# Expert attention: when GpSimd's ten bias additions run beside VectorE's gate computation

### What is the reference?

```python
gate = softmax(relu(x @ Wg1 + bg1) @ Wg2 + bg2)       # 1250 x 3
top_w, top_i = top_k(gate, 2);  top_w = softmax(top_w)
q, k = x @ Wqk + bqk                                  # three experts, 256 wide
for e in range(3):
    ve = x @ Wv[e] + bv[e]
    # e == 0: q goes through a convolution over the sequence
    att = causal_softmax(qe @ ke.T / 16)
    ys.append(att @ ve)
w_e = sum(one_hot(top_i, 3) * top_w[..., None])       # weight of each expert, 0 if not chosen
out = X + (ys * w_e) @ Wp + bp
```

### What was edited?

GpSimd waits on a new semaphore before its first bias addition. The gate's last operation on VectorE raises it; VectorE waits for it in the place of the chain's own semaphore. No work is added or taken away.

```diff
@@ semaphores
-        wg1_loaded, bg1_loaded, g2_done = sem("wg1_loaded"), sem("bg1_loaded"), sem("g2_done")
+        wg1_loaded, bg1_loaded, g2_done, gate_done = sem("wg1_loaded"), sem("bg1_loaded"), sem("g2_done"), sem("gate_done")
@@ GpSimd
             for n in range(2, 7):
                 split_tile(n)
             pool.wait_ge(loaded, 16 * 7)
+            pool.wait_ge(gate_done, 1)
             for t in range(T):
                 nc.gpsimd.tensor_tensor(X[:, t, :], X[:, t, :], bp[:], ALU.add).then_inc(biased, 1)
             for n in range(7, E_ATT * WT):
                 split_tile(n)
@@ VectorE, gate()
                 link(nc.vector.reciprocal(mg[:], mg[:]))
-                link(nc.vector.tensor_tensor(we[:], we[:], each(mg[:]), ALU.mult))
+                nc.vector.tensor_tensor(we[:], we[:], each(mg[:]), ALU.mult).then_inc(gate_done, 1)
+                dve.wait_ge(gate_done, 1)
```

### Where does the old version spend its time?

The page is one execution under the profiler, slowest core; times in us unless marked ns, Lnnn a source line. Parts: engine busy times, 40 slices in busy tenths (PEclk is TensorE's granted clock), DMA queues, the critical chain, the costliest instruction groups (busy, mean ns, idle before and its releaser), DMA issues. The chain is left out here.

```text
span 1679.3 us, 24756 instructions
## 1 busy us (share of the span) xinstructions
PE 1428.9 (85%) x8462; PEld 1106.4 (66%) x8463; DVE 1031.3 (61%) x1866; ACT 555.0 (33%) x1276; POOL 199.5 (12%) x324
## 2 busy tenths in 40 slices
PE   4898988999497389538888869999979799999997
PEld 3677776856243255338777845555558798999997
DVE  7688886267411569999999945612236563364254
ACT  4688881004410441025555531300022131232132
POOL 0222220400200000000000032000025112111200
PEclk8899998999699579869999979999979899999999
DMA  5000001133699514002121021000030001000011
GB/s 157 1 0 0 0 0 57 47 132 95 220 372 363 167 48 105 30 1 61 32 59 32 1 81 30 1 0 0 0 78 29 10 20 31 27 20 11 28 47 47
DMA packets 78374, 102.47 MB, mean 61 GB/s; under 512 B 33898, under 2 KB 58599, under 8 KB 77167
## 3 DMA queue, kind: packets, MB, share of 16 engines
q1 hardware_dynamic: 76242, 93.14, 18.4%
q0 software_dynamic: 1280, 6.29, 1.1%
q10 hardware_dynamic: 770, 1.92, 0.4%
HBM read 90.33 MB, written 11.01 MB: 60 GB/s over the span
## 5 line engine op out<-in xcount | busy, mean ns | idle before, releaser
L1564 PE MATMUL ps<-B,gat_room 125*125 125x97 f32 x1600 | 195.1, 278 | 76.4 <-DVE gat_room L1524 76.4
L1564 PEld LDWEIGHTS ps<-B,gat_room 125*125 125x125 f32 x1600 | 182.3, 190 | 89.6 <-DVE gat_room L1524 87.2
L554 PE MATMUL ps<-gat_room,expert_w 125*128 125x250 bf16 x1600 | 182.4, 272 | 21.7 <-ACT expert_w L588 21.7
L554 PEld LDWEIGHTS ps<-gat_room,expert_w 125*128 125x128 bf16 x1600 | 152.8, 98 | 46.0 <-ACT expert_w L588 29.7
L1317 DVE CUSTOM_DVE_ANT_0 g_junk<-g_srow,MN 125x1250 bf16<-125x1250 f32 x90 | 138.0, 1533 | 21.2 <-DMA g_srow<-ald 18.1
L588 ACT ACTIVATE expert_w<-expert_w,g_act_edges 125x128 bf16<-125x128 bf16 x400 | 127.7, 390 | 41.0 <-DVE expert_w L513 41.0
L1519 ACT ACTIVATE gat_room<-gat_room,g_scol 125x1250 f32<-125x1250 f32 x80 | 106.9, 1338 | 103.2 <-DVE gat_room L1513 103.2
L1513 DVE SCALAR_TENSOR_TENSOR gat_room<-g_ab,g_scol 125x1250 f32<-125x1250 f32 x80 | 121.0, 1514 | 2.2 <-PE ps L1564 1.6
L1524 DVE SCALAR_TENSOR_TENSOR gat_room<-gat_room,CT 125x1250 f32<-125x1250 f32 x80 | 116.6, 1458 | 1.4 <-ACT gat_room L1519 1.3
L1506 PE MATMUL ps<-gat_room,A 128*125 128x384 f32 x240 | 80.3, 499 | 0.0
L1506 PE MATMUL ps<-gat_room,B 128*125 128x384 f32 x240 | 79.4, 494 | 0.0
(11 more groups left out here) (366 smaller groups left out, 2873.2 us busy)
## 6 DMA issues: line engine op xcount, KB each, us to landing
expert_w<-in_L_ffn_wi_dram SPq DMA_DIRECT2D x10, 1152.0 KB, 9.5
g_ab<-abd SPq DMA_DIRECT2D x9, 1093.8 KB
arena<-in_L_ffn_wo_dram SPq DMA_DIRECT2D x8, 1152.0 KB, 13.1
gat_room<-in_L_ffn_wi_dram SPq DMA_DIRECT2D x6, 1152.0 KB, 13.0
expert_w<-in_L_ffn_wo_dram SPq DMA_DIRECT2D x6, 1152.0 KB, 13.9
g_srow<-ald SPq DMA_DIRECT2D x9, 546.9 KB
A<-in_L_gnn_W_dram SPq DMA_DIRECT2D x12, 384.0 KB, 5.4
gat_room<-in_L_gnn_W_dram SPq DMA_DIRECT2D x4, 1152.0 KB, 12.1
```

Source lines behind the costliest of these rows:

```text
L554: last = nc.tensor.matmul(sums[:, off:off + T * WIN], A[:, h, i, g, :], G[:, h, g, :], start=False, stop=True, skip_group_check=True)
L1564: last = nc.tensor.matmul(ps[:NT, bank, at:at + C + 1], P[:, i % PR, t * NT:(t + 1) * NT], hx[:, s, h, :], start=(s == 0 and t % GO == 0), ...
```

### What were the times without the change?

| | before |
|---|---|
| median of 3 runs | 1682.17 us (1680.19 to 1684.34) |
| profiled execution | 1680.54 us |
| its span | 1679.3 us |
| PE busy | 1428.9 us (85%) |
| DVE busy | 1031.3 us (61%) |
| ACT busy | 555.0 us (33%) |
| POOL busy | 199.5 us (12%) |

### What did the forecast say?

TensorE was taken as the limit except for its 12.1 us wait before the first scores. Wait 12.1 plus clock echo 3.3, about 15.4 us, less 1 us lost, gives 14.4 us: 1667.8 us, 8 times in 10 between 1663.0 and 1673.5.

### Did it help?

The kernel now needs 0.84% less time.

The changed kernel takes 1665.73 us (median of 5 runs, 1663.27 to 1667.99) against 1680.19 us for the kernel before in the same comparison: a ratio of 0.9916, 95% interval 0.9902 to 0.993. By the ratio that is 14.1 us less (11.8 to 16.5), by the two medians 14.5 us, where 14.4 us were forecast. The profiled execution took 1667.39 us, its span is 1666.2 us.

What follows compares the result with a forecast made beforehand.

Steps and rivals of the forecast that it cites:

- TensorE's wait of 12.1 us goes as a whole: Before TensorE's first scores: the gate ends before TensorE's other work does at 1299, so the whole 12.1 us goes.
- The low clock behind the pause, 3.3 us: In the 11 us behind TensorE's pause: the granted clock of 0.70 goes with the pause, saving 3.3 us.
- The gate ends at 1292.6 us: VectorE's gate, with the additions moved out from under it, should end near 1292.6 instead of 1309.3.
- The working given, 3.2 us for 19 us: In the gate: 15 selecting operations at a spacing of about 0.21 us need 3.2 us instead of 19.
- About 1 us is given back: Up to the first output scaling: no slack after the additions, VectorE's maxima operations slowed; 1 us taken as lost.
- The way to the other side: Additions slow low halves, maxima and first scaling like the gate; TensorE waits there, its clock falls, time 1684 us.

### Why was the prediction right?

The lengths here run from the gate's first operation to VectorE's first addition of an output product to `X`: 47.33 us before, 32.92 us after. The low halves are what VectorE makes behind the gate for TensorE's scores, and the maxima are those of the softmax over the scores.

The main cause: in the kernel before, each small operation of the gate with two inputs in SBUF, and the tensor-scalar ones of ten columns too, waited for the whole bias addition that GpSimd was running, so that an operation of 0.17 us took 1.77 us. That made the gate 23.8 us long instead of 7.1 us, and TensorE stood still for 12.1 us behind it. That it is the length of the running GpSimd instruction that is paid was shown by cutting each addition into four in its old place: the operations came every 0.56 us, TensorE's wait fell to 0.9 us, and the kernel took 0.991 of its former time (0.9887 to 0.9933), the same as with the change (0.9916). That it is the reading was shown by fills that read nothing in the place of the additions: 0.17 us for the two-input operations, and a ratio of 0.9905, while a cast that reads and is about as short as a fill held such an operation for 0.73 us.

Point by point:

- **TensorE's wait of 12.1 us goes as a whole.** Right. In the changed kernel the gate is through 6.4 us before TensorE comes to its first score (1293.72 and 1300.14), the low halves 3 us before it, and there is no wait. How near the edge that is was shown by releasing the additions five operations before the end of the selection: 2.8 us of wait came back and the length was 3.7 us more than in the changed kernel.
- **The low clock behind the pause, 3.3 us.** Right in kind, 0.3 us too large. The scores and values up to the first transposition took 9.93 us before (1311.24 to 1321.17) and 6.93 us after, so 3.0 us. With the pause of the kernel before filled by 48 unused matmuls, nothing else changed, the clock stayed at 1.00 and the kernel was 3.2 us faster (1.3 to 4.9). So the pause cost 15 us, a fifth of it after its end.
- **The gate ends at 1292.6 us.** The changed kernel has it at 1293.7 us in an execution in which it began 1.2 us later, so 1292.5 us. The working given, 3.2 us for 19 us, leads only to 1293.5 us; the rest is a product ahead of the selecting operations, which fell from 1.01 to 0.19 us. Nothing hangs on it, as the gate has room to spare.
- **About 1 us is given back.** The size was right, 0.9 us: the length was 32.92 us with the change and 32.05 us with the additions replaced by fills. But the 1 us had been taken and not worked out, and half of its reason was wrong, so that it fits is in part luck. Right was that no slack is left: VectorE is ready for the first output scaling just as the last addition ends (both within 0.1 us of 1311.8 us). The small operations of the maxima, which were to pay, aren't slowed at all: beside the additions the tensor-scalar of one column took 0.15 us and the reductions kept their time. What pays comes behind the additions, beside GpSimd's work on the next weight tile. The first output scaling takes 0.81 us instead of 0.34 us beside the cast (1311.81 to 1312.63), and a small product behind it, with two inputs in SBUF, takes 1.68 us instead of 0.16 us beside the subtraction (1312.71 to 1314.55). TensorE waits 0.7 us for that.
- **The way to the other side**, that the moved additions would slow the low halves, the maxima and the first scaling as they had slowed the gate, did not come about. Of the three only the scaling was slowed, by 0.5 us, and not by the additions. The low halves read one operand from PSUM and took 0.74 us for 500 columns beside the additions, as they do without them.

The sum was 12.1 + 3.3 - 1 = 14.4 us. The traces give it in three parts: up to TensorE's first score 13.47 us instead of 25.75 us (12.3 less, of which 12.1 are the wait), from there to the first transposition 6.93 instead of 9.93 us (3.0 less), and from there to the first output addition 12.52 instead of 11.65 us (0.9 more), in all 14.4 us less. The runs give 14.1 us by the ratio (11.8 to 16.5). The forecast time of 1667.8 us lies 2.1 us above the measured 1665.73 us because it was counted from the first three runs of the kernel before (1682.17 us), whose median over five is 1680.19 us.

### What carries over to other kernels?

When VectorE runs a chain of tiny dependent operations while GpSimd works on long rows, compare the duration of the same line inside and outside GpSimd's work: if it equals one GpSimd instruction, the chain pays that length at each link, and the cure is to move GpSimd's work off the chain, to cut it short, or to let it be work that does not read SBUF. Before moving it, look at what runs where it lands: here reductions, the reciprocal, operations with one of their operands in PSUM and tensor-scalar on a single column went on undisturbed, two-input operations in SBUF and tensor-scalar on 10 or 256 columns did not. Count a pause of TensorE together with the slow clock behind it (12.1 + 3.0 us here), and count a shorter chain only as far as TensorE was waiting for it: the gate became 16.8 us shorter, and 12.1 us of that counted.

### What did the runs show of the hardware?

- The waiting follows the kind of operation. Beside the additions there were measured 1.77 us for tensor-tensor with both inputs in SBUF and for tensor-scalar on 10 columns, 0.18 us for a reduction, 0.22 us for a reciprocal, 0.15 us for tensor-scalar on a single column. Beside fills tensor-scalar on 10 columns still waits (it took up to 0.74 us), tensor-tensor does not (0.17 us). Beside a cast, which has one input, tensor-tensor waits as well (0.73 us). I had taken all small operations to be alike.
- Cutting an addition of 768 columns into four costs more than its share: 0.557 us each and not 1.79 / 4 = 0.45 us, so 22.3 us instead of 17.9 us in all.
- A pause of TensorE of 2.8 us was answered by a lower clock only after it had ended: 1.00 for the 1.7 us behind the pause, then 0.53 for 3.2 us, which is near the lower level of 1.2 GHz. Behind the pause of 0.9 us beside the quartered additions the clock was 1.00 from 1299 to 1333 us, and so it was in the 7 us behind the 1.4 us that the 48 matmuls left. In the kernel before, the clock fell within the pause of 12.1 us: 1.00 from 1299 to 1302 us, 0.83 to 1305 us, then 0.50 until 1317 us, well into the scores.
